# Diagonal key blocks after the first batch: eight SBUF to SBUF transfers in place of GpSimd

### Which function is being tuned?

```python
# layer 0
query, key, value = split(x @ Wq.T + bq), split(ctx @ Wk.T + bk), split(ctx @ Wv.T + bv)
score = einsum('bhqd,bhkd->bhqk', query, key) / sqrt(16)
attn = softmax(where(mask, -inf, score))
x = layernorm(x + merge(einsum('bhqk,bhkd->bhqd', attn, value)) @ Wo.T + bo) * gamma + beta
# layer 1
Q, K, V = split(x @ Wq.T + bq), split(ctx @ Wk.T + bk), split(ctx @ Wv.T + bv)
att = merge(softmax(causal(einsum('bhqd,bhkd->bhqk', Q, K) / 4)) @ V) + x
att = layernorm(att) * ln_g + ln_b
out = gelu(att @ W1.T + b1) @ W2.T + b2 + att
```

### What was edited?

GpSimd writes both layers' blocks for the first batch only, zeros included. For each later batch SyncE writes the 8 diagonal blocks by 8 transfers a layer, each 16 partitions by 2 x 64 elements, from the keys `kt_hi` that stay in SBUF. In the queue, layer 1's eight stand behind `stack_keys(1, ...)`; layer 0's stand behind `stack_queries(1, ...)` and ahead of `stack_keys(0, ...)` and `spread_maximum`, which moves `nmx`. TensorE waits for the transfers (`kb_loaded`) or, for the values that GpSimd still places, for `vb_ready`.

```diff
@@ -115,6 +115,9 @@
     def batch(self):
         n = self.off // TPB
         return n if isinstance(self.i, int) else self.i + n
+
+    def first_batch(self):
+        return isinstance(self.i, int) and self.batch() == 0
 
     @property
     def half(self):
@@ -247,6 +250,8 @@
         qs_zeroed, stacked = sem("qs_zeroed"), [sem(f"stacked{l}") for l in range(2)]
         max_rows_ready, nmx_loaded = sem("max_rows_ready"), sem("nmx_loaded")
         kb_ready = [sem(f"kb{l}_ready") for l in range(2)]
+        kb_loaded = [sem(f"kb{l}_loaded") for l in range(2)]
+        vb_ready = [sem(f"vb{l}_ready") for l in range(2)]
         x_split = sem("x_split")
         mask_ready = sem("mask_ready")
         q_ready = [sem(f"q{l}_ready") for l in range(2)]
@@ -378,6 +383,16 @@
                         src = src.rearrange("(q i d) s -> i d q s", i=2, d=DH)[i]
                         sp.dma_start(f(ks[l][r:r + DH, :, i * KEYS:(i + 1) * KEYS]), src).then_inc(ks_loaded[l], 16)
 
+            def place_key_blocks(l, t):
+
+                wait_alone(sp, sync_passed, (kt_hi_ready, KC * (l + 1)), (sn_ready[l], t.count(SUB * KC, 0)))
+                b = t.batch()
+                flat = f(kt_hi[l][:]).rearrange("p c b s -> p c (b s)")
+                for h in range(HC):
+                    rows = slice(DH * h, DH * (h + 1))
+                    src = flat[rows, :, b * KEYS:(b + 1) * KEYS] if isinstance(b, int) else flat[rows, :, bass.ds(b * KEYS, KEYS)]
+                    sp.dma_start(f(kb_hi[l][rows, :, h * KEYS:(h + 1) * KEYS]), src).then_inc(kb_loaded[l], 16)
+
             def store_tile(t):
                 tok = slice(t.half * TOK, (t.half + 1) * TOK)
                 for m in range(KC):
@@ -430,11 +445,14 @@
                     store_keys(1)
                 if ty is not None and ty.half == 0:
                     stack_keys(1, ty)
+                    if not ty.first_batch():
+                        place_key_blocks(1, ty)
                 if tx is not None and to is not None:
                     store_tile(to)
                 if ty is not None:
                     stack_queries(1, ty, tx)
                 if tn is not None and tn.half == 0:
+                    place_key_blocks(0, tn)
                     stack_keys(0, tn)
                 if tx is not None and to is not None:
                     free_result(to)
@@ -663,8 +681,10 @@
                     out_proj_half(tx, 1, 1, ty)
                 scores_pair(l, t, 4)
                 scores_pair(l, t, 5)
-                if t.half == 0:
-                    wait(pe, kb_ready[l], KB * t.batch() + KB)
+                if t.half == 0 and t.first_batch():
+                    wait(pe, kb_ready[l], KB)
+                elif t.half == 0:
+                    wait(pe, vb_ready[l], t.batch())
 
                 if l == 0 and to is not None:
                     wait(pe, out_ready, to.count(KC, KC))
@@ -795,8 +815,10 @@
                 if tv is not None:
                     wait(pe, zsum_ready, tv.count(1, 1))
                     statistic(psF[:, 1, :], zsum[:], mean_ready)
-                if tx.half == 0:
-                    wait(pe, kb_ready[0], KB * tx.batch() + KC)
+                if tx.half == 0 and tx.first_batch():
+                    wait(pe, kb_ready[0], KC)
+                elif tx.half == 0:
+                    wait(pe, kb_loaded[0], 16 * HC * tx.batch())
                 for i in range(SUB):
                     if i == SUB - 1 and tv is not None:
                         wait(pe, sqsum_ready[1], tv.count(1, 1))
@@ -818,8 +840,10 @@
                 if to is not None:
                     w2(to, 1, FG - 1, FG, ty, tv)
                 attention(0, tx, tn, tx, ty, tv, to)
-                if ty is not None and ty.half == 0:
-                    wait(pe, kb_ready[1], KB * ty.batch() + KC)
+                if second:
+                    wait(pe, kb_ready[1], KC)
+                elif ty is not None and ty.half == 0:
+                    wait(pe, kb_loaded[1], 16 * HC * ty.batch())
                 if tv is not None:
                     w1(tv, 0, tx, ty)
                     w1(tv, 1, tx, ty)
@@ -1353,12 +1377,10 @@
                 wait_alone(pool, gpsimd_passed, (loaded["mask"], t.count(16, 16)), (st_ready[0], t.count(PAIRS, 0)))
                 pool.tensor_scalar(nm0[:], mask_raw[:], -BIG, 0.0, ALU.mult, ALU.add).then_inc(mask_ready, 1)
 
-            def blocks(l, t):
+            def place_values(l, t):
 
                 wait(pool, pv_ready[l], t.count(PAIRS, 0))
-                b = t.batch()
-                key_blocks(l, b)
-                value_blocks(l, b)
+                value_blocks(l, t.batch(), vb_ready[l])
 
             def key_blocks(l, b):
                 for c in range(KC):
@@ -1368,12 +1390,12 @@
                                        src.unsqueeze(1).to_broadcast([P, HC, KEYS]),
                                        head[:].unsqueeze(2).to_broadcast([P, HC, KEYS]), ALU.mult).then_inc(kb_ready[l], 1)
 
-            def value_blocks(l, b):
+            def value_blocks(l, b, ready=None):
                 pool.wait_ge(v2_ready, l + 1)
                 src = v2[l][:].rearrange("p b d -> p (b d)")
                 src = src[:, b * D:(b + 1) * D] if isinstance(b, int) else src[:, bass.ds(b * D, D)]
                 pool.tensor_tensor(vb[l][:], src.rearrange("p (q d) -> p q d", q=PAIRS),
-                                   half[:].unsqueeze(1).to_broadcast([P, PAIRS, 2 * DH]), ALU.mult).then_inc(kb_ready[l], 1)
+                                   half[:].unsqueeze(1).to_broadcast([P, PAIRS, 2 * DH]), ALU.mult).then_inc(ready or kb_ready[l], 1)
 
 
             def constant(name, dst):
@@ -1419,7 +1441,7 @@
                         residual_sum(tv)
                         square_sum(tv, sq)
                     if ty is not None and ty.half == 0:
-                        blocks(1, ty)
+                        place_values(1, ty)
                     for g in range(FG):
                         if g == FG - 1 and tn is not None:
                             split_x(tn)
@@ -1431,7 +1453,8 @@
                             square_sum(ty, c0)
                 if tx is not None and ty is not None and tv is None:
                     pool.wait_ge(kt_hi_ready, 2 * KC)
-                    blocks(1, ty)
+                    key_blocks(1, 0)
+                    value_blocks(1, 0)
                     second_weights()
                 if tn is not None and tv is None:
                     split_x(tn)
@@ -1447,7 +1470,7 @@
                 if tn is not None:
                     mask_rows(tn)
                     if tn.half == 0:
-                        blocks(0, tn)
+                        place_values(0, tn)
 
             run_steps(pool, step)
 
```

### What does the profiler show before the change?

How to read it: one execution, slowest core, us unless ns; L and a number is a source line. 1 busy time by engine, 2 the same in 40 slices (tenths; PEclk the granted TensorE clock), 3 DMA queues, 4 the chain that set the end, 5 groups by cost and what they waited for, 6 DMA issues and landing times.

```text
span 541.5 us, 6964 instructions
## 1 busy us (share of the span) xinstructions
PE 493.3 (91%) x2228; PEld 328.8 (61%) x2228; DVE 332.6 (61%) x461; ACT 301.3 (56%) x459; POOL 204.9 (38%) x161
## 2 busy tenths in 40 slices
PE   3889896967999999999999999999999998859997
PEld 2637553623585768665757576666666675525776
DVE  4626866377556876488649774877487747743311
ACT  2146252433786378626872687358835873346680
POOL 6203230241085307640663156513633253004652
PEclk9988877786999999999999999999999999978999
DMA  7681605041131624061507150615041500320011
GB/s 242 145 262 40 156 18 129 6 109 48 45 75 31 163 57 98 1 157 41 119 1 168 43 131 2 143 53 116 2 112 59 117 4 0 89 70 0 1 39 41
DMA packets 36543, 42.43 MB, mean 78 GB/s; under 512 B 15650, under 2 KB 19364, under 8 KB 36516
## 3 DMA queue, kind: packets, MB, share of 16 engines
q1 hardware_dynamic: 35684, 41.30, 30.1%
q10 hardware_dynamic: 832, 0.80, 0.5%
HBM read 11.41 MB, written 5.24 MB: 31 GB/s over the span
## 4 chain that ended last, share of the span: by engine, by line
PE 77%; DVE 8%; ACT 5%; SPq 4%; DMA 3%; issue 2%; POOL 0%; DVEq 0%; ACTq 0%
PE psP L456 9%; PE psP L457 8%; PE psP L458 8%; PE psS L607 7%; PE psS L578 5%; PE psA L463 4%; PE psA L465 4%; PE psA L464 4%; PE psF L711 4%; PE psF L623 3%; PE psS L611 3%; PE psP L623 3%; PE psF L626 3%; PE psP L626 3%; PE psS L580 2%
## 5 line engine op out<-in xcount | busy, mean ns | idle before, releaser
L1427 POOL TENSOR_TENSOR h_lo<-h_f,h_hi 128x512 fp32r<-128x512 f32 x64 | 86.3, 1363 | 174.9 <-ACT h_hi L932 174.7
L951 ACT ACTIVATE probs<-psS 128x512 f32<-128x512 f32 x128 | 70.1, 593 | 48.0 <-PE psS L611 20.3
L1183 DVE TENSOR_REDUCE mx<-psS 128x8 f32<-128x512 f32 x128 | 82.6, 684 | 22.9 <-PE psS L580 11.6
L578 PE MATMUL psS<-kb_hi,q_hi 128*128 128x512 f32 x128 | 57.4, 479 | 8.5 <-DVE mx L1183 7.0
L607 PE MATMUL psS<-qs,ks 128*128 128x512 f32 x128 | 57.5, 470 | 8.3 <-DMA qs<-nmx 4.6
L456 PE MATMUL psP<-n_hi,w_hi 128*128 128x512 f32 x128 | 52.1, 407 | 1.1 <-DVE n_lo L1223 0.6
L926 ACT ACTIVATE h_f<-psP,b1f 128x512 f32<-128x512 f32 x64 | 43.9, 686 | 12.7 <-PE psP L458 8.9
L457 PE MATMUL psP<-n_lo,w_hi 128*128 128x512 f32 x128 | 50.1, 392 | 0.0
L458 PE MATMUL psP<-n_hi,w_lo 128*128 128x512 f32 x128 | 50.0, 390 | 0.0
L607 PEld LDWEIGHTS psS<-qs,ks 128*128 128x128 f32 x128 | 26.2, 206 | 34.1 <-issue 13.6
L456 PE MATMUL psP<-h_hi,w_hi 128*128 128x512 f32 x96 | 41.6, 434 | 0.0
(11 more groups left out here) (152 smaller groups left out, 1035.5 us busy)
## 6 DMA issues: line engine op xcount, KB each, us to landing
qs<-q_hi SPq DMA_DIRECT2D x128, 128.0 KB, 2.3
qs<-q_lo SPq DMA_DIRECT2D x64, 128.0 KB, 2.3
x_raw<-in_xT SPq DMA_DIRECT2D x8, 512.0 KB, 4.1
outT<-res SPq DMA_DIRECT2D x16, 256.0 KB, 2.1
ks<-kt_hi_scratch SPq DMA_DIRECT2D x32, 32.0 KB, 1.9
raw_w<-in_w1T SPq DMA_DIRECT2D x1, 1024.0 KB, 7.4
raw_w<-in_w2T SPq DMA_DIRECT2D x1, 1024.0 KB, 9.8
raw_wq<-in_wqT SPq DMA_DIRECT2D x2, 256.0 KB, 4.8
```

The lines of the kernel that those rows point to most:

```text
L578: last = pe.matmul(psS[:, c, :], q_hi[l][:, c, tok], kb_hi[l][:, c, :], start=True, stop=not masked)
L951: act.activation(probs[:, p % NPB, :], psS[:, p % 2, :], ACT.Exp, scale=SCALE).then_inc(pr_ready[l], 1)
L1183: dve.tensor_reduce(mx[l][:, i, c * HC:(c + 1) * HC], psS[:, c, :].rearrange("p (h k) -> p h k", k=KEYS), AXX, ALU.max).then_inc(mx_ready[ ...
L1427: pool.tensor_tensor(h_lo[:, g, :], h_f[:, g % NHF, :], f(h_hi[:, g, :]), ALU.subtract).then_inc(h_lo_ready, 1)
```

### How fast was the old version?

| what | value |
|---|---|
| time, median of 3 (lowest to highest) | 543.67 us (543.02 to 543.82) |
| profiled execution: time, span | 543.34 us, 541.5 us |
| TensorE busy, matmuls | 493.3 us, 91% of the span |
| VectorE, ScalarE, GpSimd busy | 332.6 us (61%), 301.3 us (56%), 204.9 us (38%) |
| chain that ended last, by engine | PE 77%, DVE 8%, ACT 5%, SPq 4%, DMA 3% |
| GpSimd writing `kb_hi` (L1367) | 16 instructions, median 1.04 us, first at 12.8 us, last at 410.7 us |
| the one at the end of step 3 (layer 0, batch 2) | two instructions, 228.75 to 231.24 us |
| TensorE waiting for `nmx` before L607 | 4.6 us in all, 2 times |

### Did it help?

The kernel now needs 3.2% more time.

The changed kernel takes 560.11 us (559.39 to 561.21, four runs) where the kernel before takes 543.42 us (543.02 to 543.82, four runs beside them): 1.0325 times as long, with a 95% interval of 1.029 to 1.036. It is slower by 16.7 us. The profiled spans are 557.6 and 541.5 us, 16.1 us apart.

What follows compares the result with a forecast made beforehand. TensorE was taken to bound the kernel; 543.7 - 1.3 (VectorE's gain) + 6 (waits in steps 3 and 5) + 1 (step 1) = 549.4 us, range 545.2 to 553.0 us, chance of slower 0.84.

Steps and rivals of the forecast that it cites:

- The bottleneck and the path: Whole kernel: TensorE, busy 91% of the span, bounds it; GpSimd mostly idle; layer 1's eight transfers fall into a slack stretch.
- The price in the queue: SyncE's queue, steps 3 and 5: layer 0's eight at 0.65 us delay the maxima 3.3 us; TensorE waits 3.0 us each.
- the 0.3 us of slack: Steps 3 and 5: allowance for TensorE between the maxima's landing and the scores that read them, 0.3 us.
- Step 1: Same queue order in another setting: loss estimated at 1 us, between 0 and 3.
- The help to VectorE: VectorE's 1.33 us instruction beside GpSimd's pair, at 228.75 and 341 us: removal gives back 0.65 us twice, 1.3 in all.
- The case for the other side: SyncE's queue: issues of 0.25 us or less fit the free 1.9 us, leaving VectorE's gain, 542.3 us; faster: chance 0.09.

### Why was the prediction right in direction and wrong in size?

The main cause is shown: layer 0's eight transfers stood ahead of the row maxima in one in-order queue, so TensorE stood waiting for the maxima in three steps (1, 3 and 5, in which layer 0's blocks for the next batch are made), 13.2 us more than before, and then ran for a while at its lower clock. With the same transfers moved behind the maxima the kernel took 539.07 us where the kernel before, beside it, took 540.42, the same within the measurement.

The forecast named that place and that queue, and a slower kernel, but said 5.7 us of loss where 16.7 were measured. Point by point:

- The bottleneck and the path held. TensorE bounds the kernel, GpSimd's own time is off the path, layer 1's eight transfers fall into slack: with those alone made by transfers, the kernel took 540.11 us against 540.42.
- The price in the queue was mis-sized. The forecast had the eight transfers delay the maxima by their issue time less the 1.9 us that the queue had free. It put one at 0.65 us, read from the issues of 128 KB transfers. The eight took 6.09 us, 0.76 each with the gaps between them, though each moves 8 KB. In steps 3 and 5 the maxima went out 4.4 us later than before and not 3.3, and TensorE waited 4.04 us, not 3.0: 2.1 us more over the two steps. The 0.3 us of slack that the forecast gave TensorE held.
- Step 1 was mis-sized. It was put at 1 us, without a row of that step. In the kernel before, the queue finished the stacked keys there at 94.28 us and the maxima were ready at 94.49 us, so it had 0.2 us free and not 1.9. The eight took 5.29 us, 0.66 each, and nearly all of it became waiting: TensorE's wait grew from 0.23 to 5.31 us. The step grew by 4.0 us, 3.0 more than forecast.
- The clock was left out of the sum. Behind the waits of steps 3 and 5 the granted clock was 0.71 and 0.57, and the stretch from the first scores to the first products with the values took 5.9 and 7.1 us where it had taken 4.2 at 1.00: 4.6 us that the forecast had no term for. With 16 more products, of unused result, put into the gap, the clock stayed at 1.00 and the two steps together were 4.3 us shorter than in the changed kernel, so the low level came from TensorE standing still. The Trainium skill states a rule that fits, on the page "TensorE: Matmul & The Clock Gate", section "What's actually happening": "the default state is throttled, and activity releases the throttle". The traces agree: in step 5, products that start 0.23 us apart before the 4.04 us of idle time start 0.42 us apart after it.
- The help to VectorE was mis-sized. GpSimd's pair of key instructions was held to lengthen one VectorE instruction from 0.69 to 1.33 us, twice in the run, worth 1.3 us. With the pair gone the instruction still took 1.04 us: GpSimd's instruction for the values (238.43 to 239.17 us) now runs beside it, for which the forecast had no term; that this one does the rest of the lengthening was not tested. TensorE's wait behind VectorE fell from 0.73 to 0.43 us. With the transfers behind the maxima, where no new wait hides the gain, steps 3 and 5 were shorter by 0.28 and 0.30 us, 0.6 us in all, 0.7 less than forecast. The Trainium skill, page "SBUF — State Buffer", section "Who interferes with whom", names one shared port pair of VectorE and GpSimd, held by one of them at a time; the three durations, 0.69 us alone, 1.04 and 1.33 beside GpSimd, agree with it in kind. The instruction that was lengthened reads two operands from SBUF; the next one of VectorE (230.37 us), which reads one from SBUF and one from PSUM, took 0.69 us beside the same pair.

These four steps account for the miss: 2.1 + 3.0 + 4.6 + 0.7 = 10.4 us, and with the 5.7 us forecast 16.1 us, the difference of the profiled spans. The stated range had no term for the clock either; its top, 553.0 us, lies 1.6 us above the sum with the largest waits named (543.7 - 1.3 + 6 + 3 = 551.4 us). The case for the other side should read 542.4 us, not 542.3.

The corrected sum, from the two traces: the waits cost 4.04 us each in steps 3 and 5, which had none before, and 5.31 - 0.23 in step 1, 13.2 us; the lower clock costs 1.7 and 2.9 us there and some 0.9 us in step 1 (6.9 us for the scores behind the wait, 6.0 before), 5.5 us; VectorE gives back 0.6 us. A later stretch of step 1 took 16.0 us where it had taken 18.0, at a clock of 0.80 instead of 0.72, 2.0 us back. 13.2 + 5.5 - 0.6 - 2.0 = 16.1 us, the difference of the spans. That the last term, and the 0.9 us of step 1, are due to the clock was not tested.

### What carries over to other kernels?

A transfer has a price in the queue that issues it, and the bytes did not set it here (0.73 us for 8 KB, 0.46 for 32 KB, 0.64 for 128 KB): before work is moved to an in-order queue, look at what stands behind it there and how long the queue has free before that. Here the place alone decided: the same eight transfers, a few lines further down, cost nothing. And a new wait of a busy TensorE should be priced with the stretch at the lower clock that may follow it, not at its length alone.

### What did the runs show that was not expected?

- The SyncE queue took no less time to issue a transfer of 8 KB within SBUF (0.73 us in the loop, eight in 5.82 us; 0.65 us in step 1, eight in 5.17 us) than one of 128 KB (0.64 us, eight in 5.14 us), while a stacked-keys transfer of 32 KB took 0.46 us (four in 1.84 us). What sets the price was not tested.
- Equal waits cost unequal amounts: behind the same 4.04 us of idle time the stretch lost 1.7 us in step 3 and 2.9 us in step 5. In step 5 the products were slow from the first one behind the wait; in step 3 they started at full pace and became slow only 1.2 us later, from 224.42 us on, until 227.92. So a lower clock can come after work has resumed. Behind 1.05 and 1.09 us of idle time, with four of the eight transfers ahead of the maxima, the stretch lost nothing (4.3 us, clock 1.00).
- The kernel before alone took 535.9 to 543.8 us in 19 runs on one chip. Two of the kernels here, with the same products on TensorE, show where such a difference can lie: step 1, where TensorE has gaps in any case (12.06 us of products in a stretch of 16.3 us, in the kernel before). From its maxima to the next passed 56.9 us with the clock at 1.00 behind the wait for the maxima (eight transfers moved behind them) and 61.8 us with it at 0.67 (layer 1's transfers alone). That the runs of the kernel before differ for this reason was not traced.
